# Prologue of a state-space and expert kernel: the order of its loads, four PSUM banks for the first projections, and the place of its modulation rows

### Which function is being tuned?

```python
mod = (_silu(c) @ wmod).reshape(8, 6, 1, -1)
sa, ca, ga, sb, cb, gb = (mod[:, i] for i in range(6))
ga = (2 * (ga >= 0) - 1) * jnp.maximum(jnp.abs(ga), 0.25)   # gb likewise
h = _layernorm(x) * (1 + ca) + sa
xs, z = jnp.split(jnp.einsum('bld,ed->ble', h, in_proj_w), 2, axis=-1)   # 512 channels each
xs = _silu(causal_conv4(xs, conv_w) + conv_b)
x_dbl = jnp.einsum('bld,ed->ble', xs, x_proj_w)          # 16 for dt, 16 for B, 16 for C
dt = softplus(x_dbl[..., :16] @ dt_proj_w.T + dt_proj_b)
# state[t] = exp(dt * A) * state[t-1] + dt * B * xs ;  y = sum(C * state) + D * xs, A = -exp(A_log)
h = _ln((y * _silu(z)) @ out_proj_w.T + h, ln1_w, ln1_b)
f = leaky(h @ ffn_w1.T + ffn_b1) @ ffn_w2.T + ffn_b2
x = x + ga * _ln(f + h, ln2_w, ln2_b)
h = _layernorm(x) * (1 + cb) + sb
x = x + gb * sum_over_top2_experts(relu(h @ w1[e] + b1[e]) @ w2[e] + b2[e])
```

### What does the change do?

It alters the prologue in these points.

- The x of sequence 0 is loaded second. Of the modulation weights the first 512 columns, those of the modulation columns, come next; the rest comes later into other tiles, and so does the z half of the input projection.
- Seven loads that the first front needs have a semaphore of their own, the identity has another. The wait of ScalarE and TensorE for all loads goes from the prelude to the first scan stage; the exponential of A_log goes to the place of the first tap and waits for the seven.
- In sequence 0, the four x projections write four banks, and the second half of the turned x a fifth; they no longer wait for the taps or for the first half to be copied. The SiLU of sequence 0 is done in two halves, with its table loaded ahead, and each half of the x_dbl product waits for its half.
- The modulation rows (the product on TensorE, now of the last 1,024 columns, and the small VectorE operations after it) go from the prologue to places 0 and 7 of the first scan stage. Their store goes to place 20, and the first skip product waits for them.
- The padding rows are stored in the prelude, and GpSimd clears 258 columns for them where it cleared 4,096.

```diff
@@ -212,15 +212,14 @@
-        flat_b = b_bc[:, :, :].rearrange("p n l -> p (n l)")
-        w_mod = flat_b[:, 0:FT * 6 * DM].rearrange("p (k n) -> p k n", k=FT)
-        cond_t = flat_b[:, 3072:3072 + FT * B].rearrange("p (k b) -> p k b", k=FT)
-        mod8 = flat_b[0:B, 3328:3328 + 6 * DM].rearrange("p (k n) -> p k n", k=6)
-        row8 = flat_b[0:B, 4864:4864 + 5 * DM].rearrange("p (k n) -> p k n", k=5)
-        ln2w8 = flat_b[0:B, 6144:6144 + DM]
-        ln2b8 = flat_b[0:B, 6400:6400 + DM]
-        mag8 = flat_b[0:B, 6656:6656 + 2 * DM].rearrange("p (k n) -> p k n", k=2)
-        sgn8 = flat_b[0:B, 7168:7168 + 2 * DM].rearrange("p (k n) -> p k n", k=2)
+        w_mod_first = b_bc[:, 0:FT, :]
+        w_mod_rest = [norm[:, :, :].rearrange("p q n -> p (q n)"), h2_t[:, :, :].rearrange("p f l -> p (f l)")]
+        cond_t = logits[:, 0:FT, 0:B]
+        mod8 = yg[0:B, :, :].rearrange("p j l -> p (j l)")[:, 0:4 * DM].rearrange("p (k n) -> p k n", k=4)
+        ln2w8, ln2b8 = mod_row[0:B, 0, :], mod_row[0:B, 1, :]
+        mag8 = mod_row[0:B, 2:4, :]
+        sgn8 = f1[0:B, 2, :].rearrange("p (k n) -> p k n", k=2)
+        row8, gate8 = x1[0:B, :, :], h3[0:B, 0, 0:DM]
         flat_c = c_bc[:, :, :].rearrange("p n l -> p (n l)")
...
@@ -316,10 +319,18 @@
-        NW = 26
+        NFRONT, NW = 7, 21
         block = ctx.enter_context(nc.Block())
+
+        def x_bank(s, j):
+            if isinstance(s, int) and s == 0:
+                return (fp[:, :], ss[0][:, 0, :], ss[0][:, 1, :], ss[1][:, 0, :])[j]
+            return fp[:, :]
+
+        def turn_bank(s, f):
+            return ss[1][:, 1, :] if isinstance(s, int) and s == 0 and f == 1 else fp[:, :]
@@ -362,18 +373,26 @@
             def prelude():
-                sp.dma_start(cond_t, t["cond_t"].rearrange("(k p) b -> p k b", p=P)).then_inc(mod_in, 16)
-                sp.dma_start(w_mod, t["wmod"].rearrange("(k p) n -> p k n", p=P)).then_inc(mod_in, 16)
+                w_mod = t["wmod"].rearrange("(k p) n -> p k n", p=P)
+                in_proj = t["in_proj_t"].rearrange("(k p) n -> p k n", p=P)
+                sp.dma_start(cond_t, t["cond_t"].rearrange("(k p) b -> p k b", p=P)).then_inc(cond_in, 16)
                 load_x(0)
+                sp.dma_start(w_mod_first, w_mod[:, :, 0:L]).then_inc(mod_in, 16)
+                sp.dma_start(ident[:, :], t["ident"]).then_inc(ident_in, 16)
                 for dst, src in (
-                    (ident[:, :], t["ident"]),
-                    (w_in[:, :, :], t["in_proj_t"].rearrange("(k p) n -> p k n", p=P)),
+                    (w_in[:, :, 0:DI], in_proj[:, :, 0:DI]),
                     (conv_w[:, :, :], t["conv_w"].rearrange("(j p) k -> p j k", p=P)),
...
                     (w_dt[:, :], t["dt_proj_t"]),
+                    (a_neg[:, :, :], t["A_log"].rearrange("(j p) n -> p j n", p=P)),
                     (dt_b[:, :], t["dt_b"]),
-                    (a_neg[:, :, :], t["A_log"].rearrange("(j p) n -> p j n", p=P)),
+                ):
+                    sp.dma_start(dst, src).then_inc(front_in, 16)
+                for dst, src in (
+                    (w_mod_rest[0], w_mod[:, 0, L:6 * DM]),
+                    (w_mod_rest[1], w_mod[:, 1, L:6 * DM]),
+                    (w_in[:, :, DI:2 * DI], in_proj[:, :, DI:2 * DI]),
                     (d_skip[:, :], t["D"]),
@@ -394,21 +413,21 @@
                     sp.dma_start(dst, src).then_inc(loaded, 16)
-
-            def store_rows():
-
-                sp.wait_ge(rows_ready, 1)
-                sp.dma_start(d["mod_rows"], row8[:, 0:4, :]).then_inc(rows_stored, 16)
-
-                sp.dma_start(d["gate_rows"][0:B, :], row8[:, 4, :]).then_inc(rows_stored, 16)
                 sp.wait_ge(pool_set, 1)
-                sp.dma_start(d["gate_rows"][B:B + 1, :], pad_rows[0:1, 0, 0:DM]).then_inc(rows_stored, 16)
-                sp.wait_ge(rows_stored, 48)
-
+                sp.dma_start(d["gate_rows"][B:B + 1, :], pad_rows[0:1, 0, 0:DM]).then_inc(inits_stored, 16)
                 sp.dma_start(d["region"][IDLE_ROW:IDLE_ROW + ROWS, :].rearrange("(k p) n -> p k n", p=P),
...
                 sp.dma_start(d["pads"], pad_rows).then_inc(inits_stored, 16)
-                sp.wait_ge(inits_stored, 32)
+
+            def pads_stored():
+                sp.wait_ge(inits_stored, 48)
+
+            def store_rows():
+
+                sp.wait_ge(rows_ready, 1)
+                sp.dma_start(d["mod_rows"], row8).then_inc(rows_stored, 16)
+                sp.dma_start(d["gate_rows"][0:B, :], gate8).then_inc(rows_stored, 16)
+                sp.wait_ge(rows_stored, 32)
@@ -451,8 +470,8 @@
             program(sp, prelude,
-                    front={1: [next_x], 40: [first_only(store_rows)], 51: [store_bc], 55: [load_bc(0)], 56: [load_bc(1)], 60: [load_bc(2)], 62: [load_bc(3)]},
-                    gates={}, back={13: [load_res]}, tail={2: [store_x1]}, scan=lambda s, n: None, scans_over=load_w1)
+                    front={1: [next_x], 51: [first_only(pads_stored), store_bc], 55: [load_bc(0)], 56: [load_bc(1)], 60: [load_bc(2)], 62: [load_bc(3)]},
+                    gates={20: [first_only(store_rows)]}, back={13: [load_res]}, tail={2: [store_x1]}, scan=lambda s, n: None, scans_over=load_w1)
             sp.wait_ge(ends_ready, 1)
...
@@ -575,17 +594,21 @@
             def prelude():
-                act.wait_ge(mod_in, 32)
+                act.wait_ge(cond_in, 16)
                 act.wait_ge(consts_set, 1)
...
                 nc.scalar.preload_act_table_set("natural_log_exp_and_others")
+
+            def decay_rates():
+                act.wait_ge(front_in, 16 * NFRONT)
+                nc.scalar.activation(a_neg[:, :, :], a_neg[:, :, :], ACT.Exp, bias=0.0).then_inc(a_ready, 1)
+                act.wait_ge(a_ready, 1)
+                nc.scalar.activation(a_neg[:, :, :], a_neg[:, :, :], ACT.Identity, scale=-1.0, bias=0.0).then_inc(a_ready, 1)
+                nc.scalar.preload_act_table_set("silu_and_others")
+
+            def slope_bias():
                 act.wait_ge(loaded, 16 * NW)
-                nc.scalar.activation(a_neg[:, :, :], a_neg[:, :, :], ACT.Exp).then_inc(a_ready, 1)
-                act.wait_ge(a_ready, 1)
-                nc.scalar.activation(a_neg[:, :, :], a_neg[:, :, :], ACT.Identity, scale=-1.0,
-                                     bias=0.0).then_inc(a_ready, 1)
-                nc.scalar.activation(f1_slope_b[:, :], f1_b[:, :], ACT.Identity, scale=SLOPE,
-                                     bias=0.0).then_inc(a_ready, 1)
+                nc.scalar.activation(f1_slope_b[:, :], f1_b[:, :], ACT.Identity, scale=SLOPE, bias=0.0).then_inc(a_ready, 1)
                 act.wait_ge(a_ready, 3)
@@ -600,7 +623,7 @@
                         act.wait_ge(mod_copied, 2 + s + 1)
-                    nc.scalar.activation(h_t[:, f, :], fp[:, :], ACT.Identity, scale=mod_now[:, 2 + f:3 + f],
+                    nc.scalar.activation(h_t[:, f, :], turn_bank(s, f), ACT.Identity, scale=mod_now[:, 2 + f:3 + f],
                                          bias=mod_now[:, f:f + 1]).then_inc(h_ready, 1)
@@ -610,13 +633,20 @@
                     wait_apart(act, xin_full, JT * s + j + 1, consts_set)
-                    nc.scalar.activation(xs[:, j, :], fp[:, :], ACT.Identity,
+                    nc.scalar.activation(xs[:, j, :], x_bank(s, j), ACT.Identity,
                                          scale=conv_w[:, j, DC - 1:DC], bias=conv_b[:, j:j + 1]).then_inc(tap_last, 1)
                 return step
+
+            def first_silu():
+                act.wait_ge(conv_done, 2)
+                nc.scalar.activation(xs[:, 0:2, :], xs[:, 0:2, :], ACT.Silu, bias=0.0).then_inc(xs_ready, 1)
...
                 wait_apart(act, conv_done, JT * (s + 1), consts_set)
-                nc.scalar.activation(xs[:, :, :], xs[:, :, :], ACT.Silu).then_inc(xs_ready, 1)
+                if isinstance(s, int) and s == 0:
+                    nc.scalar.activation(xs[:, 2:4, :], xs[:, 2:4, :], ACT.Silu, bias=0.0).then_inc(xs_ready, 1)
+                else:
+                    nc.scalar.activation(xs[:, :, :], xs[:, :, :], ACT.Silu, bias=0.0).then_inc(xs_ready, 2)
                 nc.scalar.preload_act_table_set("natural_log_exp_and_others")
@@ -629,6 +659,7 @@
                         wait(act, out_full, 2 * s)
+                        act.wait_ge(rows_ready, 1)
                     nc.scalar.activation(yg[:, j, :], xs[:, j, :], ACT.Identity, scale=d_skip[:, j:j + 1],
@@ -822,9 +853,9 @@
                     front={13: [next_modulation], 22: [root("x", LN_EPS_OUT)], 26: [nx[0], nx[1]], 27: [nx[2], nx[3]], 29: [hidden(0)],
-                           30: [hidden(1)], 34: [tap(0)], 41: [tap(1)], 49: [tap(2)], 52: [tap(3)], 53: [silu_x], 57: [copy_xdbl],
+                           30: [hidden(1)], 34: [first_only(decay_rates), tap(0)], 41: [tap(1)], 49: [tap(2), first_only(first_silu)], 52: [tap(3)], 53: [silu_x], 57: [copy_xdbl],
```

(76 more changed lines are left out.)

### What does the profiler show before the change?

One profiled execution on the slowest core, in us unless ns is written; L12 is line 12 of the kernel. 1 busy time (PEld: TensorE's weight loads), 2 busy tenths in 40 slices (PEclk: granted clock), 3 DMA queues, 4 the chain that ended last, 5 costly groups with the idle time before them and its releaser, 6 DMA issues. The chain is left out here.

```text
span 1800.8 us, 23446 instructions
## 1 busy us (share of the span) xinstructions
PE 1505.3 (84%) x6298; PEld 984.0 (55%) x6299; DVE 1216.7 (68%) x1450; ACT 943.9 (52%) x2320; POOL 1235.2 (69%) x726
## 2 busy tenths in 40 slices
PE   3477898889799799789789798661799999999997
PEld 1122344444344354354354354431799999999996
DVE  2299899899899899899899899502333333333332
ACT  1364686576676676776775775431233333333332
POOL 0187798889889889879969979523355555555553
PEclk9588999899899899899899999785899999999998
DMA  3310500600600600600600500422822332232222
GB/s 120 131 69 0 224 1 1 235 12 12 235 12 12 235 12 12 234 12 12 233 13 12 223 12 12 167 79 59 254 55 54 58 55 53 53 58 53 55 53 36
DMA packets 62762, 145.24 MB, mean 81 GB/s; under 512 B 11526, under 2 KB 43680, under 8 KB 54392
## 3 DMA queue, kind: packets, MB, share of 16 engines
q1 hardware_dynamic: 42600, 108.20, 16.3%
q0 software_dynamic: 20112, 36.46, 9.7%
HBM read 121.85 MB, written 23.84 MB: 81 GB/s over the span
## 5 line engine op out<-in xcount | busy, mean ns | idle before, releaser
L553 POOL TENSOR_TENSOR bx<-u,wide 128x1024 f32<-128x1024 f32 x256 | 600.0, 2354 | 104.5 <-DVE ss L1209 58.3
L1001 PE MATMUL ysum<-hc,ident 128*128 128x512 f32 x832 | 430.6, 648 | 87.3 <-DVE yg L1109 53.7
L1209 DVE TENSOR_TENSOR_SCAN ss<-ss,bx 128x1024 f32<-128x1024 f32 x208 | 476.1, 2289 | 35.1 <-POOL bx L553 25.1
L1464 ACT ACTIVATE hidden<-up,b 128x128 f32<-128x128 f32 x568 | 177.3, 363 | 375.0 <-PE up L1490 375.0
L1001 PEld LDWEIGHTS ysum<-hc,ident 128*128 128x128 f32 x832 | 161.9, 205 | 292.4 <-issue 194.9
L1433 POOL DMA_INDIRECT out<-result,tokens x71 | 166.3, 2343 | 197.7 <-DVE result L1554 187.8
L816 ACT ACTIVATE ss<-dt,a_neg 128x512 f32<-128x512 f32 x256 | 176.0, 687 | 230.5 <-DVE hc L1224 199.1
L1490 PEld LDWEIGHTS up<-rows_t,w 128*128 128x128 f32 x2272 | 267.1, 194 | 4.5 <-DVE tokens L1531 1.0
L1490 PE MATMUL up<-rows_t,w 128*128 128x128 f32 x2272 | 267.5, 277 | 0.6 <-DVE tokens L1531 0.6
L1224 DVE TENSOR_TENSOR hc<-ss,wide 128x1024 f32<-128x1024 f32 x208 | 253.4, 1218 | 14.2 <-PE ysum L1001 6.6
L1504 PE MATMUL down<-w_all,hidden 128*128 x1136 | 257.0, 380 | 0.0
(11 more groups left out here) (162 smaller groups left out, 1841.6 us busy)
## 6 DMA issues: line engine op xcount, KB each, us to landing
wide<-bc SPq DMA_DIRECT2D x64, 1024.0 KB, 8.6
rows<-region POOLq DMA_DIRECT2D x71, 129.0 KB, 3.5
wide<-in_w SPq DMA_DIRECT2D x8, 1024.0 KB, 11.2
w_all<-in_w SPq DMA_DIRECT2D x8, 1024.0 KB, 7.3
f<-in_x SPq DMA_DIRECT2D x8, 512.0 KB, 11.1
x<-in_x SPq DMA_DIRECT2D x8, 512.0 KB, 3.6
mod_row<-mod_rows SPq DMA_DIRECT2D x8, 512.0 KB, 4.3
out<-x SPq DMA_DIRECT2D x8, 512.0 KB, 11.7
```

Of the source, the lines that this page charges most:

```text
L553: nc.gpsimd.tensor_tensor(bx[:, q % NBX, :, :], u[:, j, :].unsqueeze(1).to_broadcast([P, 2, L]), b_bc[:, st:st + 2, :], ALU.mult).then_inc ...
L1001: nc.tensor.matmul(ysum[:, :], ident[:, :], state, start=(st == 0), stop=(st == DS - 1)).then_inc(y_summed, 1)
L1209: nc.vector.tensor_tensor_scan(flat(states), flat(decays), flat(bx[:, q % NBX, :, :]), 0.0, ALU.mult, ALU.add).then_inc(scan_done, 1)
L1464: last = nc.scalar.activation(hidden[par][:, m, :], up[c][:, (m % 2) * ROWS:(m % 2 + 1) * ROWS], ACT.Relu, bias=b1[par][:, m:m + 1])
```

### How long did it take before?

| | before |
| --- | --- |
| profiled execution's own time, its span | 1802.48 us, 1800.8 us |
| busy: TensorE, VectorE, ScalarE, GpSimd | 84%, 68%, 52%, 69% |
| 0 to 34 us: VectorE busy, TensorE busy | 2.44 us, 11.97 us |
| 34 to 72 us: VectorE, TensorE, granted TensorE clock | 14.23 us, 18.73 us, 0.60 |
| 120 to 140 us, in the first scan stage: VectorE busy | 19.86 of 20 us |
| 240 to 370 us, a later scan stage: VectorE busy | 122.03 of 130 us |
| four x statistics end (start 12.25 plus 1.41; aggregate to) | 14.14 us |
| table load and SiLU of the convolved x | 1.28 us and 1.91 us |

### What was expected?

The prediction took the prologue to be a chain of waits overlapping with nothing: 32 to 36 us removed, 4 to 5 given back for row parts, net 27 to 35, likeliest 31. Forecast 1770.5 us, range 1764 to 1778.

### Faster or slower?

The kernel now needs 1.6% less time.

The changed kernel took 1772.76 us (median of four runs, 1769.05 to 1774.59) against 1801.69 us beside it: a ratio of 0.9835, 95% interval 0.9815 to 0.9855, so 28.9 us less. In the table and the rows, a tap is one of the four terms of the convolution, of which ScalarE makes the first and VectorE the other three; x_dbl is the product that holds dt, B and C. The profiled execution took 1774.59 us, its span 1773.0 us.

A forecast was written before the change was run, and what follows sets the result against it.

The forecast's parts named there:

- 32 to 36 us for the way to x_dbl: Prologue: 32 to 36 us removed ahead of the first scan stage, all reaching the end since nothing there overlaps.
- The steps were as argued: Prologue: x turned by 18.6 us, projections done by 28 to 33, taps by 32.7 to 37, x_dbl by 36 to 41.
- TensorE's eight remaining row matmuls fall where it waits for VectorE, and cost nothing: First scan stage, TensorE: the modulation row product moved there would fit into its waits for VectorE, at no cost.
- charged with 4 to 5 us: First scan stage, VectorE: row parts, 5.4 us less one copy of about 0.6, go between scans and cost 4 to 5.
- VectorE runs the first scan stage without a gap: First scan stage: VectorE was taken to have no idle time between scans, so row parts put there are given back.
- some of the cost would be absorbed: After the row parts: their 4 to 5 us would perhaps be partly absorbed in later short stalls; no size given.
- its likeliest 31: Whole kernel: net gain of 27 to 35 us, likeliest 31, for a time of 1770.5 us.

### Why was the prediction right, and where a term was wrong?

**The main cause: the prologue was a chain of waits with nothing beside it, and its end moved from 84.62 to 49.06 us.** The prediction gave 32 to 36 us for the way to x_dbl, the product that holds dt, B and C; its copy moved by 35.4. The steps were as argued. ScalarE had stood until the last load at 20.66 and now followed the statistics of x; with the product of the modulation rows away as well, the first x projection moved from 34.21 to 18.90, 15.3 us. From that projection to the end of the last tap it took 29.2 us and now 13.7, another 15.5. The SiLU and x_dbl took 9.2 us and now 4.6.

**The four banks are the largest single part.** With one shared bank put back alone, the kernel took 1786.95 us, 14.2 more than the 1772.76 of the change: rounds of 7.12 us each instead of projections that run on, and a first scan 13.5 us later. With the wait of ScalarE for all loads put back alone, the first scan came 9.0 us later, and with the modulation rows put back alone, 8.2. That leaves 4.9 of the 35.6 us, which fits the 4.6 by which SiLU and x_dbl became shorter; neither the split SiLU nor the new order of the loads was put back by itself.

**The step that failed: "TensorE's eight remaining row matmuls fall where it waits for VectorE, and cost nothing".** They were put at place 0 of the stage, but within a place the state sum (TensorE's addition of the scanned states times C) comes first. So TensorE idled 8.20 us for the first state and only then did the rows, 4.8 us, with the third dt product behind them. The decays that ScalarE makes for the fourth scan come after its work on that product, and VectorE stood 6.51 us before this scan where it had stood 2.79: 3.7 us. With the product put before that state sum alone, the wait was 2.79 us again. With the rows moved back into the prologue, into its idle stretches or not, it was 3.61 and 3.82, and TensorE did the state sums at a granted clock of 0.50; so 2.7 to 2.9 us came from the product in the stage, and the rest goes with the clock.

**The row parts, the small VectorE operations behind that product, were charged with 4 to 5 us and took 5.6.** Without one large copy they would have taken 4.8, as reckoned; the other 0.8 is the small copy that opens them, which in the prologue had been done at 20.66 us, beside the chain, and was slower here (last section). The prediction's premise that VectorE runs the first scan stage without a gap was not quite true either: it had stood 2.79 us before the fourth scan. That some of the cost would be absorbed held by chance: of 9.3 us given back, 1.6 came again at the 30th scan and 0.5 by the 33rd, and 0.2 were lost between. At the first of these the kernel before had waited for state sums while TensorE was granted 0.52 of its clock, and the changed kernel was granted 1.00 and did not wait.

So 35.6 - 3.7 - 5.6 + 1.9 gives 28.2 us; the spans differ by 27.8 and the medians by 28.9. The prediction's own terms, 32 to 36 less 4 to 5, add up to 27 to 32 us; its likeliest 31, and so 1770.5 us, leaned on an absorption to which it gave no price. That the sum came so near is in part luck: the 3.7 put at nothing and the 0.6 to 1.6 by which the row parts exceeded their charge met a prologue near the top of its range and the 1.9 that came again. The 2.3 us between forecast and median lie within the spread of the runs (1769.05 to 1774.59).

**What the prediction did not see: moving the modulation rows was worth nothing.** It took 8.2 us out of the prologue and put 9.3 into the stage. With the rows put back into the prologue alone, the kernel took 1770.69 us, and the fifth scan started at 74.71 us against 74.77. With the same rows in idle stretches of the prologue (the product between the halves of x_dbl, the row parts after the last tap), it took 1764.03 us, and the fifth scan started at 66.07. So the gain is that of the banks, of the waits and, as far as the sum above shows, of the split SiLU.

### What carries over to other kernels?

Where one stage has nothing beside it, each wait in it counts in full: follow the first chain from the first load to the first steady work, and free its buffers. Work moved out of such a stage is not free where it lands; look for the engine's own idle stretch, and for where in its list the instruction stands, since a place in the list that comes behind a waiting instruction lies after the idle time and not in it. Judge a move of a few microseconds by the start of the next steady work, since the end time can hide it.

### What was not expected of the hardware?

**A copy on VectorE that lasts as long as GpSimd's instruction.** The copy of 128 x 8 numbers that opens the row parts took 0.16 to 0.17 us where GpSimd was idle, 0.90 and 1.77 us in the scan stage. Both times it ended with the product that GpSimd had under way. The timeline of GpSimd after the change, and then in the run that put the row product ahead of the first state sum (there the copy ran from 66.30 to 68.07):

```profile
67.68 2.35 POOL L572 TENSOR_TENSOR bx<-u,wide 128x1024 f32<-128x1024 f32 x1 [2.79 <-DVE ss L1241]
```

```profile
65.69 2.34 POOL L572 TENSOR_TENSOR bx<-u,wide 128x1024 f32<-128x1024 f32 x1
```

The ends are 70.03 and 70.06, 68.03 and 68.07. In the runs with one bank and with the wait for all loads the copy took 0.89 and 0.90 us and ended within 0.04 us of GpSimd's product as well. The Trainium skill, "SBUF — State Buffer", section "Who interferes with whom", says that a copy in VectorE's two-port mode and a GpSimd instruction exclude each other, and that the later one waits for all of the other; the trace agrees, by the four ends above, though it does not name the mode that the copy ran in.

**The same matmuls at one clock or the other, by when they come.** State sums and dt products that the changed kernel did from 187.4 to 191.5 us at a granted clock of 1.00 (2.4 GHz) were at 0.50 (1.2 GHz) from 185 to 189 us with the row product ahead of the first state sum, where the stage had begun 2.4 us sooner; the wait of the scan behind them was 2.79 us in the one and 4.69 in the other. Of the other runs, those with one bank and with the wait for all loads had 4.69 us there too, and those with the rows in the prologue 2.79 and 2.80. So a lead of 2 us can vanish later on. That this is also why runs of one kernel spread over 5 us is not shown.

**A wait of ScalarE at each return of the loop, in one kernel only.** The kernel in which ScalarE waits for all loads has one wait more in ScalarE's list, and lost 2.2, 1.6 and 2.5 us more at the first scans of the fifth, sixth and seventh stages, where the loop over the stages goes back to its start. ScalarE stood there 5.8 to 6.3 us on nothing that the profile names. Its timeline, and the line for a queue of instructions on the page of that kernel:

```profile
591.52 0.69 ACT L848 ACTIVATE ss<-dt,a_neg 128x512 f32<-128x512 f32 x1 [6.31 <-issue]
```

```profile
q14 instruction: 44, 0.36, 0.1%
```

The pages of the kernel before and of the changed one have 29 packets in that queue, and neither shows such a wait on ScalarE. The 15 more are read as code fetched anew on each return, and their times fit: they fall five to a return, the first two of them inside ScalarE's wait (588.8 and 589.7 us in the wait that ended at 591.52), while the changed kernel has no packet of this queue between 556.6 and 990.4 us. That the added wait brought it about was not tried by itself, and this kernel ran on another chip than the four runs before it. The Trainium skill, "Runtime: NRT & Kernel Launch", section "Instruction fetch mechanics", says that a taken branch whose target is not in the two pages held must first fetch it; the packets agree, and that the one wait moved the loop over such a boundary is an inference.
